# Summing normed rows times keys, and applying the value weights once at the end, in a graph layer's projecting stage

## The chip, the core and the metric

The kernel runs on one core of one Trainium2 chip. The metric is the time on the device in microseconds, and the figure for a kernel is the median of its runs. The engines are named as in the profile: PE (TensorE, matmuls) with PEld (its weight loads), DVE (VectorE), ACT (ScalarE), POOL (GpSimd) and SP (SyncE, which here issues DMAs).

## What is computed

The program has two layers of a graph network on 3125 nodes of 256 features, with 50000 edges. Each layer adds to the nodes a graph convolution and a linear attention, and then a mixture of experts. The change lies in the linear attention of the second layer:

```
q = jnp.einsum('bnc,oc->bno', x, Wq) ...        # 8 heads of 32
kv = jnp.einsum('bnc,oc->bno', x, Wkv) ...      # k and v
q = jax.nn.elu(q) + 1.0
k = jax.nn.elu(k) + 1.0
k_sum = k.sum(axis=2)
D_inv = 1.0 / jnp.maximum(jnp.einsum('bhnd,bhd->bhn', q, k_sum), 1e-06)
context = jnp.einsum('bhnd,bhne->bhde', k, v)
attn = jnp.einsum('bhnd,bhde->bhne', q, context) * D_inv[..., None]
```

Here x is the layer-normed rows of all nodes. `context` is the sum over nodes of key times value, for each head; since v is x times the value weights, the sum over nodes can be taken of key times x and the weights applied to the sum. Beside this, the graph convolution needs two projections of the same rows (x_j and x_i) and two scores made of them (a1 and a2).

## The kernel before

The second layer begins with the stage `project`. The nodes are cut into 25 tiles of 125 rows (`T` = 25; `P` = 125 rows a tile) with 256 features (`D`), which are two halves of 128 (`KD` = 2). The tiles are taken in five rounds (`GR`) of five (`GT`), with one loop over the rounds on each engine; the five tiles of a round are written out. All numbers are fp32, and each matmul of the program is two records in the trace. Every engine has its own queue in program order, and semaphores order them against each other.

For a tile, the work goes like this:

- DVE makes the normed rows (`norm`, L1618) in `xs`, which has a slot per tile of a round.
- PE turns them (`turn`, L1678) into `pT`; ACT copies them to `xT`, to `k.xnT`, and the rows themselves to `k.xn` (`take`, L1588 to L1590).
- PE multiplies: `pJ` (L1704, for x_j), then `pK` and `pV` (L1711, keys and values), and one increment of `kv_mm` follows the last of the value matmuls. Then it turns the next tile, makes `pI` (L1719, for x_i), and after this comes `sums_and_a1` of the tile before: the context sums `pc` (L1687), where the stationary side is the keys and the moving side 257 columns, the values and one column of row validity that gives the key sums; and the score `pA` (L1693).
- DVE makes x_j (L1642, L1648), its score (L1650), and the keys: the low half of elu (L1646), then, behind ACT's exponential (L1606), `kk` (L1653); then x_i (L1656) and the copy of the score of the tile before (`keep_a1`, L1623).
- ACT copies the values and the validity into `vv` (L1602, L1601) ahead of the next tile's `take`.
- POOL adds, once per round, the normed rows and the projection's bias to the residual (L1561, L1563), as soon as ACT has kept the round's five tiles (`kept`).
- SP stores the round's x_j rows.

PE's next round begins with a turn that needs DVE's first norm of the round, and that stands in DVE's queue behind the last `keep_a1` of the round before. After the last round, PE closes the sums with a matmul of zeros (L1726), and DVE copies 8 blocks of 32 × 32 of the context and 8 of the key sums out of PSUM into `k.ctx` (L1664, L1665), whose other places are zero. A barrier follows, and then the stage `aggregate` gathers edge rows with POOL.

## Time and profile before

| | us |
|---|---|
| median of 3 runs | 2570.64 |
| runs | 2566.39 to 2570.81 |
| the profiled execution, its own time | 2563.12 |
| its span, first to last instruction | 2561.4 |
| of the span, the projecting stage | 1283 to 1446 |
| PE busy in 1283 to 1450 | 141.83 |
| DVE busy in 1283 to 1450 | 99.20 |
| ACT busy in 1283 to 1450 | 56.93 |
| POOL busy in 1283 to 1450 | 32.97 |

The profile is of one execution. Its mean granted clock of TensorE is 0.851 over the whole span and 0.93 in this stage, where 1 is 2.4 GHz and 0.5 is 1.2 GHz. Busy times of PE overlap, since matmuls are pipelined, so starts tell its pace better than durations.

### The profile page before, as it was taken

What the parts mean: (1) busy time and instruction counts of PE and PEld (TensorE: products, weight loads), DVE (VectorE), ACT (ScalarE), POOL (GpSimd) and SP (SyncE); (2) the same over time, 40 slices, a digit from 0 to 9 for tenths busy, and PEclk for the clock granted to TensorE, in tenths of its full rate; (3) what the DMA queues carried; (4) which work ended last, traced back from release to release, by engine and by line L of the source; (5) the groups of instructions that cost most, each with busy time, mean ns of one, the idle gap of its engine ahead of it and who ended that gap; (6) DMA issues with size and microseconds to landing.
All of it is one profiled execution on the core that took longest, in us unless ns stands there. A gap on an engine that the chain in (4) does not pass through costs nothing. (4 is left out here: it accounts for less than half of the span.)

```text
span 2561.4 us, 41481 instructions
## 1 busy us (share of the span) xinstructions
PE 1873.0 (73%) x9976; PEld 1471.3 (57%) x9976; DVE 1526.5 (60%) x3628; ACT 1042.2 (41%) x2274; POOL 1555.1 (61%) x1234
## 2 busy tenths in 40 slices
PE   1899877877777884799188776776766509999980
PEld 0677543444433783799177544444443409999980
DVE  8999765555555332466656566666666405666653
ACT  4788500000000232565333355555554205556550
POOL 0566477777777003777412477777775168878866
PEclk9999888777777895899689889889898559999995
DMA  8000233333333102666200233333334136666654
GB/s 348 1 1 1 68 106 105 104 104 104 105 105 101 15 0 92 220 239 236 60 11 21 62 109 108 108 108 108 108 108 82 45 113 248 232 241 235 240 186 149
DMA packets 114677, 303.57 MB, mean 119 GB/s; under 512 B 25364, under 2 KB 64408, under 8 KB 101464
## 3 DMA queue, kind: packets, MB, share of 16 engines
q0 software_dynamic: 50816, 130.72, 18.4%
q1 hardware_dynamic: 44096, 152.25, 16.2%
q10 hardware_dynamic: 19736, 20.29, 2.3%
q8 instruction: 9, 0.15, 0.0%
q14 instruction: 20, 0.16, 0.0%
HBM read 256.59 MB, written 46.57 MB: 118 GB/s over the span
## 5 line engine op out<-in xcount | busy, mean ns | idle before, releaser
L894 PE MATMUL p_part<-edge_rows,one_hot 128*128 128x256 f32 x1664 | 613.1, 484 | 298.3 <-DVE one_hot L744 133.3
L894 PEld LDWEIGHTS p_part<-edge_rows,one_hot 128*128 128x128 f32 x1664 | 321.8, 226 | 552.4 <-DVE one_hot L744 222.2
L665 POOL DMA_INDIRECT edge_rows<-xn_d,gather_idx x416 | 394.0, 947 | 149.6 <-issue 123.1
L665 POOL DMA_INDIRECT edge_rows<-xj_d,gather_idx x416 | 394.1, 947 | 134.1 <-issue 114.5
L1319 POOL TENSOR_TENSOR w_lo_e<-w_raw_early,w_hi_e 128x2048 fp32r<-128x2048 f32 x72 | 332.3, 4633 | 67.2 <-ACT w_hi_e L1282 67.2
L793 DVE TENSOR_TENSOR node_sums<-node_sums,p_part 128x256 f32 x416 | 174.9, 420 | 202.9 <-PE p_part L894 200.0
L673 ACT ACTIVATE gather_idx<-sorted_edges 128x4 int32 (+1 forms) x214 | 42.7, 201 | 506.9 <-PE p_part L894 481.9
L1302 ACT ACTIVATE p_H_e<-p_H_e,bias_e 128x256 f32<-128x256 f32 x384 | 155.8, 444 | 226.9 <-PE p_H_e L1376 226.9
L685 ACT ACTIVATE att<-a_rows,edge_rows 128x128 f32 x416 | 160.9, 399 | 210.3 <-DMA edge_rows<-xj_d,gather_idx 209.0
L744 DVE SCALAR_TENSOR_TENSOR one_hot<-iota_row,sorted_edges,att 128x128 f32<-128x128 f32 x416 | 144.5, 348 | 147.3 <-ACT att L685 135.9
L364 POOL DMA_INDIRECT edges_d<-scatter_rec,scatter_idx x115 | 136.9, 1190 | 150.5 <-ACT scatter_rec L410 122.4
L1374 PE MATMUL p_Y_e<-w_hi_e,h_hi_e 128*128 128x256 f32 x768 | 222.7, 290 | 0.0
L1374 PE MATMUL p_H_e<-x_hi_e,w_hi_e 128*128 128x256 f32 x768 | 214.6, 279 | 5.7 <-POOL w_lo_e L1319 5.7
L1376 PE MATMUL p_H_e<-x_hi_e,w_lo_e 128*128 128x256 f32 x768 | 214.2, 279 | 0.0
L1375 PE MATMUL p_H_e<-x_lo_e,w_hi_e 128*128 128x256 f32 x768 | 214.1, 279 | 0.0
L1375 PE MATMUL p_Y_e<-w_lo_e,h_hi_e 128*128 128x256 f32 x768 | 213.6, 278 | 0.0
L1376 PE MATMUL p_Y_e<-w_hi_e,h_lo_e 128*128 128x256 f32 x768 | 213.6, 278 | 0.0
L793 DVE TENSOR_TENSOR x_res<-x_res,p_part 128x256 f32 x416 | 171.7, 413 | 37.3 <-PE p_part L894 29.7
L582 PE MATMUL p_sorted<-hot_tile,hot_row 128*128 128x416 f32 x828 | 187.2, 371 | 5.9 <-DVE hot_row L512 1.0
L1357 DVE CAST h_hi_e<-p_H_e 128x512 fp32r<-128x512 f32 x192 | 131.5, 685 | 99.7 <-ACT p_H_e L1302 99.7
L582 PEld LDWEIGHTS p_sorted<-hot_tile,hot_row 128*128 128x128 f32 x828 | 143.9, 191 | 52.4 <-DVE hot_row L512 40.9
L747 DVE TENSOR_SCALAR one_hot<-iota_row,sorted_edges 128x128 f32<-128x128 f32 x416 | 148.7, 358 | 32.0 <-issue 31.5
(335 smaller groups left out, 3968.3 us busy)
## 6 DMA issues: line engine op xcount, KB each, us to landing
w_raw_early<-in_f_w SPq DMA_DIRECT2D x78, 1024.0 KB, 5.1
w_raw_e<-in_f_w SPq DMA_DIRECT2D x24, 1024.0 KB, 5.1
rows_e<-rows_d SPq DMA_DIRECT2D x50, 256.0 KB, 2.8
rows_d<-zero_rows SPq DMA_DIRECT2D x24, 512.0 KB, 18.0
y_d<-out_rows_e ACTq DMA_DIRECT2D x48, 256.0 KB, 3.1
edge_rows<-xn_d,gather_idx POOLq DMA_INDIRECT x416, 2.7
edge_rows<-xj_d,gather_idx POOLq DMA_INDIRECT x416, 2.8
bias_e<-in_f_b SPq DMA_DIRECT2D x50, 132.0 KB, 2.3
```

Of the source, the lines that this page charges most:

```text
L582: last = nc.tensor.matmul(pS[i][:, 0:ET], hot_p[j % HS][:, i, :], hot_t[j % HS][:, :], start=False, stop=False)
L665: g.indirect_dma_start(out=rows[:, s, :], out_offset=None, in_=table, in_offset=bass.IndirectOffsetOnAxis(ap=idx[:, s // QT, s % QT:s % QT ...
L685: sc.activation(att[:, s:s + 1, :], k.a1[:, bass.ds(bins[s % H], 1), :], ACT.Sigmoid, bias=rows[:, s, D:D + 1]).then_inc(att_ready, 1)
L744: v.scalar_tensor_tensor(hot[:, s, :], k.iota[:, 0:P], e[:, 0, 1:2], att[:, s, :], ALU.is_equal, ALU.mult).then_inc(hot_ready, 1)
L747: v.tensor_scalar(hot[:, s, :], k.iota[:, 0:P], e[:, 0, 1:2], e[:, 0, 2:3], ALU.is_equal, ALU.mult).then_inc(hot_ready, 1)
L793: v.tensor_tensor(dst, dst, part[s % 4][0:P, 0:D].unsqueeze(1), ALU.add).then_inc(added, 1)
L894: nc.tensor.matmul(part[s % 4][0:P, 0:D], hot[:, s, :], rows[:, s, 0:D], start=True, stop=True).then_inc(summed, 1)
L1302: s.activation(half, half, act, bias=bias[h][:, 2 * q + f:2 * q + f + 1]).then_inc(acted, 1)
L1319: g.tensor_tensor(lo[p][slot][:, :], raw[p][slot], hi[p][slot][:, :].bitcast(F32), ALU.subtract).then_inc(w_lo[p], 1)
L1374: nc.tensor.matmul(out, stationary[0], moving[0], start=first, stop=False)
L1375: nc.tensor.matmul(out, stationary[0], moving[1], start=False, stop=False)
L1376: return nc.tensor.matmul(out, stationary[1], moving[0], start=False, stop=last)
```

## The change

The value projection of each tile is gone: `pV`, `vv` and the semaphore `v_ready`, with ACT's copies. `kv_mm` now follows the key matmuls. The context sums `pc` now have the normed rows `xs` as the stationary side and the keys `kk` as the moving side, 256 columns. The key sums have a PSUM tile of their own, `pS`, made by two matmuls of one column for each tile (keys stationary, row validity moving). Since PE reads `xs` for the sums, `norm` waits until the sums of the same slot one round before are made. At the end the sums are copied to SBUF (`kx`), multiplied with the value weights by four matmuls of 256 columns, and the blocks are copied as before, those of the key sums ahead of it.

```diff
@@ -1533,17 +1533,17 @@
 
         xs, xT = sb("p_rows", [P, GT, D]), sb("p_rowsT", [128, GT, KD, P])
         xj, z, junk = sb("xj", [P, GT, XJW]), sb("xj_z", [P, D]), sb("xj_wa2", [P, D])
-        low, kk, vv = sb("k_low", [P, D]), sb("k_feat", [P, GT, D]), sb("v_rows", [P, GT, D + 1])
+        low, kk = sb("k_low", [P, D]), sb("k_feat", [P, GT, D])
         xi = sb("xi_T", [128, GT, KD, P])
         ba, warm = sb("ba12", [128, 1]), sb("warm", [128, 1])
-        zero = sb("zero_row", [1, D + 1])
-        pT, pJ, pK, pV, pI, pA = (ps(n) for n in ("p_pT", "p_xj", "p_k", "p_v", "p_xi", "p_a1"))
+        zero, kx = sb("zero_row", [1, D]), sb("xk_sums", [128, KD, D])
+        pT, pJ, pK, pI, pA, pS = (ps(n) for n in ("p_pT", "p_xj", "p_k", "p_xi", "p_a1", "p_ksum"))
         pc = [ps(f"p_ctx{i}") for i in range(KD)]
         normed, turned, copied, kept = sem("p_normed"), sem("p_turned"), sem("p_copied"), sem("p_kept")
         init, vec, var_ready, root_ready = sem("p_init"), sem("p_vec"), sem("p_var"), sem("p_root")
         xj_mm, kv_mm, xi_mm, a1_mm, ctx_mm = sem("xj_mm"), sem("kv_mm"), sem("xi_mm"), sem("a1_mm"), sem("ctx_mm")
         xj_max, xi_max, xj_free, z_ready = sem("xj_max"), sem("xi_max"), sem("xj_free"), sem("z_ready")
-        a2_ready, v_ready, low_ready, exp_ready = sem("a2_ready"), sem("v_ready"), sem("low_ready"), sem("exp_ready")
+        a2_ready, low_ready, exp_ready, ctx_out = sem("a2_ready"), sem("low_ready"), sem("exp_ready"), sem("ctx_out")
         k_ready, xi_ready, a1_ready, xj_out, sums = sem("k_ready"), sem("xi_ready"), sem("a1_ready"), sem("xj_out"), sem("p_sums")
 
         with nc.Block() as block:
@@ -1575,7 +1575,7 @@
 
             @block.scalar
             def _(s):
-                one_ahead(s, kept, copied, v_ready, xi_ready, exp_ready)
+                one_ahead(s, kept, copied, xi_ready, exp_ready)
                 norm_root_scalar(s, k, var_ready, root_ready, 1)
                 s.activation(warm[:, :], k.ones[:, 0:1], ACT.Exp)
                 s.wait_ge(init, 5)
@@ -1596,10 +1596,8 @@
                         m = r * GT + t
                         s.wait_ge(kv_mm, m + 1)
                         if t == 0:
-                            s.wait_ge(ctx_mm, 1 + r * GT)
+                            s.wait_ge(ctx_mm, 1 + GT + r * GT)
                             s.wait_ge(a1_mm, 1 + r * GT)
-                            s.activation(vv[:, :, D], k.valid[:, bass.ds(r * GT, GT)], ACT.Copy).then_inc(v_ready, 1)
-                        s.activation(vv[:, t, 0:D], pV[0:P, 0:D], ACT.Copy).then_inc(v_ready, 1)
                         if t + 1 < GT:
                             take(r, t + 1)
                         s.wait_ge(low_ready, m + 1)
@@ -1615,6 +1613,7 @@
 
                 def norm(r, t):
                     one = bass.ds(r * GT + t, 1)
+                    v.wait_ge(ctx_mm, 1 + r * GT + t + 1)
                     v.tensor_scalar(xs[:, t:t + 1, :], k.x[:, one, :], k.mean[:, one], k.rstd[:, one],
                                     ALU.subtract, ALU.mult).then_inc(normed, 1)
 
@@ -1658,18 +1657,25 @@
                         if t:
                             keep_a1(m - 1)
                     keep_a1(r * GT + GT - 1)
-                v.wait_ge(ctx_mm, 1 + T + 1)
+                v.wait_ge(ctx_mm, 1 + GT + T + 1)
+                for i in range(KD):
+                    v.tensor_copy(kx[:, i, :], pc[i][:, 0:D]).then_inc(ctx_out, 1)
+                for h in range(HEADS):
+                    i, q = h * HD // 128, h * HD % 128
+                    v.tensor_copy(k.ctx[q:q + HD, i, 1, q:q + HD], pS[q:q + HD, i:i + 1].broadcast_to([HD, HD]))
+                v.wait_ge(ctx_mm, 1 + GT + T + 2)
                 for h in range(HEADS):
                     i, q = h * HD // 128, h * HD % 128
                     v.tensor_copy(k.ctx[q:q + HD, i, 0, q:q + HD], pc[i][q:q + HD, h * HD:(h + 1) * HD])
-                    v.tensor_copy(k.ctx[q:q + HD, i, 1, q:q + HD], pc[i][q:q + HD, D:D + 1].broadcast_to([HD, HD]))
 
             @block.tensor
             def _(pe):
                 one_ahead(pe, ctx_mm, a1_mm, xi_mm)
+                slots_free(pe, GT, ctx_mm)
                 pe.wait_ge(init, 5)
                 for i in range(KD):
-                    nc.tensor.matmul(pc[i][:, 0:D + 1], k.ones[0:1, :], zero[:, :], start=True, stop=False)
+                    nc.tensor.matmul(pc[i][:, 0:D], k.ones[0:1, :], zero[:, :], start=True, stop=False)
+                nc.tensor.matmul(pS[:, 0:KD], k.ones[0:1, :], zero[:, 0:KD], start=True, stop=False)
 
                 def turn(m, t):
                     pe.wait_ge(normed, m + 1)
@@ -1682,10 +1688,12 @@
                 def sums_and_a1(r, t):
                     m = r * GT + t
                     pe.wait_ge(k_ready, 1 + m + 1)
-                    pe.wait_ge(v_ready, 1 + m + 1 + r + 1)
                     for i in range(KD):
-                        last = nc.tensor.matmul(pc[i][:, 0:D + 1], kk[:, t, i * 128:(i + 1) * 128], vv[:, t, :],
-                                                start=False, stop=False)
+                        nc.tensor.matmul(pc[i][:, 0:D], xs[:, t, i * 128:(i + 1) * 128], kk[:, t, :],
+                                         start=False, stop=False)
+                    for i in range(KD):
+                        last = nc.tensor.matmul(pS[:, i:i + 1], kk[:, t, i * 128:(i + 1) * 128],
+                                                k.valid[:, bass.ds(m, 1)], start=False, stop=False)
                     last.then_inc(ctx_mm, 1)
                     pe.wait_ge(xi_max, m + 1)
                     pe.wait_ge(a1_ready, 1 + m)
@@ -1705,11 +1713,9 @@
                                                     start=i == 0, stop=i == KD - 1)
                         last.then_inc(xj_mm, 1)
                         pe.wait_ge(k_ready, 1 + m)
-                        pe.wait_ge(v_ready, 1 + m + r + (t > 0))
-                        for bank, at in ((pK, 0), (pV, D)):
-                            for i in range(KD):
-                                last = nc.tensor.matmul(bank[0:P, 0:D], xT[:, t, i, :], w["m1_WkvT"][:, i, at:at + D],
-                                                        start=i == 0, stop=i == KD - 1)
+                        for i in range(KD):
+                            last = nc.tensor.matmul(pK[0:P, 0:D], xT[:, t, i, :], w["m1_WkvT"][:, i, 0:D],
+                                                    start=i == 0, stop=i == KD - 1)
                         last.then_inc(kv_mm, 1)
                         if t + 1 < GT:
                             turn(m + 1, t + 1)
@@ -1723,7 +1729,13 @@
                             sums_and_a1(r, t - 1)
                     sums_and_a1(r, GT - 1)
                 for i in range(KD):
-                    last = nc.tensor.matmul(pc[i][:, 0:D + 1], k.ones[0:1, :], zero[:, :], start=False, stop=True)
+                    nc.tensor.matmul(pc[i][:, 0:D], k.ones[0:1, :], zero[:, :], start=False, stop=True)
+                nc.tensor.matmul(pS[:, 0:KD], k.ones[0:1, :], zero[:, 0:KD], start=False, stop=True).then_inc(ctx_mm, 1)
+                pe.wait_ge(ctx_out, KD)
+                for i in range(KD):
+                    for j in range(KD):
+                        last = nc.tensor.matmul(pc[i][:, 0:D], kx[:, j, i * 128:(i + 1) * 128],
+                                                w["m1_WkvT"][:, j, D:2 * D], start=j == 0, stop=j == KD - 1)
                 last.then_inc(ctx_mm, 1)
```

On PE, the tile in slot 2 of a round, before. `p_k` and `p_v` are the keys and values, `p_pT` the turned rows of the next tile, `p_xi` the projection for x_i, `p_ctx` and `p_a` the sums and score of the tile before; ISA and REGISTER_ALU rows work out the values that waits and addresses need:

```order
L1704 MATMUL p_xj<-w_g_W,p_rowsT 128x256 x2
L1708 ISA
L1711 MATMUL p_k<-w_m_WkvT,p_rowsT 128x256 x2
L1711 MATMUL p_v<-w_m_WkvT,p_rowsT 128x256 x2
L1676 ISA
L1678 MATMUL p_pT<-ident,p_rows 128x128 x2
L1719 MATMUL p_xi<-p_rowsT,w_g_W 128x128 x4
L1687 MATMUL p_ctx<-v_rows,k_feat 128x257 x2
L1693 MATMUL p_a<-xi_T,w_g_wa 128x128 x2
```

And the same place after the change:

```order
L1712 MATMUL p_xj<-w_g_W,p_rowsT 128x256 x2
L1717 MATMUL p_k<-w_m_WkvT,p_rowsT 128x256 x2
L1682 ISA
L1684 MATMUL p_pT<-ident,p_rows 128x128 x2
L1725 MATMUL p_xi<-p_rowsT,w_g_W 128x128 x4
L1692 MATMUL p_ctx<-k_feat,p_rows 128x256 x2
L1695 ISA
L1695 MATMUL p_ksum<-row_valid,k_feat 128x1 x2
L1701 MATMUL p_a<-xi_T,w_g_wa 128x128 x2
```

The next turn follows the keys directly, and the two one-column matmuls stand between the sums and the score. On DVE, the end of the stage before (the closing of the loop over rounds, then the first and last of the copies that alternate between context and key sums, 16 in all) and after:

```order
L1630 COMPARE_AND_BRANCH
L1664 COPY mix_ctx<-p_ctx 32x32
L1665 COPY mix_ctx<-p_ctx 32x32
L1664 COPY mix_ctx<-p_ctx 32x32
L1665 COPY mix_ctx<-p_ctx 32x32
```

```order
L1662 COPY xk_sums<-p_ctx 128x256 x2
L1665 COPY mix_ctx<-p_ksum 32x32 x8
L1669 COPY mix_ctx<-p_ctx 32x32 x8
L1549 UNCONDITIONAL_BRANCH
L710 UNCONDITIONAL_BRANCH
```

Two wide copies now come first, the eight of the key sums follow them, and the eight of the context wait for PE's four new matmuls.

## Rows read from the trace of the kernel before

**Rows 1.** Groups of instructions by line, 1283 to 1450 us: count, busy us, mean ns

```profile
L1711 PE MATMUL p_v<-w_m_WkvT,p_rowsT 128*128 128x256 f32 x100 | 26.2, 386 | 0.0
```

**Rows 2.** Timeline of PE, one round: start us, us, what, count, idle before

```profile
1352.70 0.43 PE L1678 MATMUL p_pT<-ident,p_rows 128*128 128x128 f32 x2 [1.49 <-DVE p_rows L1618]
...
1354.64 1.03 PE L1711 MATMUL p_k<-w_m_WkvT,p_rowsT 128*128 128x256 f32 x4
1355.50 1.03 PE L1711 MATMUL p_v<-w_m_WkvT,p_rowsT 128*128 128x256 f32 x4
1356.36 0.38 PE L1678 MATMUL p_pT<-ident,p_rows 128*128 128x128 f32 x2
1356.58 1.06 PE L1719 MATMUL p_xi<-p_rowsT,w_g_W 128*128 128x128 f32 x8
1357.48 1.11 PE L1704 MATMUL p_xj<-w_g_W,p_rowsT 128*128 128x256 f32 x4
1358.88 1.13 PE L1711 MATMUL p_k<-w_m_WkvT,p_rowsT 128*128 128x256 f32 x4 [0.29 <-DVE k_feat L1653]
1359.84 1.03 PE L1711 MATMUL p_v<-w_m_WkvT,p_rowsT 128*128 128x256 f32 x4
...
1370.74 0.38 PE L1678 MATMUL p_pT<-ident,p_rows 128*128 128x128 f32 x2
```

**Rows 3.** Timeline of DVE, the same round

```profile
1356.56 0.42 DVE L1646 TENSOR_SCALAR k_low<-p_k 128x256 f32<-128x256 f32 x1 [1.25 <-PE p_v L1711]
...
1358.32 0.42 DVE L1653 SCALAR_TENSOR_TENSOR k_feat<-p_k,k_feat 128x256 f32<-128x256 f32 x1 [0.53 <-ACT k_feat L1606]
...
1373.03 2.41 DVE L1656 SCALAR_TENSOR_TENSOR xi_T<-xi_T 128x256 f32<-128x256 f32 x1
...
1376.30 2.18 DVE L1648 SCALAR_TENSOR_TENSOR xj<-xj_z 128x256 f32<-128x256 f32 x1
```

**Rows 4.** Timeline of ACT, the same round

```profile
1353.23 0.38 ACT L1588 ACTIVATE p_rowsT<-p_pT 128x256 f32<-128x256 f32 x1 [5.53 <-PE p_pT L1678]
...
1357.03 0.38 ACT L1588 ACTIVATE p_rowsT<-p_pT 128x256 f32<-128x256 f32 x1
...
1357.86 0.42 ACT L1606 ACTIVATE k_feat<-k_low 128x256 f32<-128x256 f32 x1
```

**Rows 5.** Timeline of POOL, the same round

```profile
1372.25 2.90 POOL L1561 TENSOR_TENSOR x_res<-x_res,x_normed 128x1280 f32<-128x1280 f32 x1 [23.84 <-ACT x_normed L1590]
1375.23 2.96 POOL L1563 TENSOR_TENSOR x_res<-x_res,w_m_bp 128x1280 f32<-128x1280 f32 x1
```

**Rows 6.** Timeline of PE in the second routing stage, eight-column matmuls

```profile
2000.47 0.86 PE L1101 MATMUL p_L_r<-w_f_gw,rowsT_r 128*128 128x8 f32 x4
2001.18 0.67 PE L1094 MATMUL p_T_r<-ident,rows_r 128*128 128x128 f32 x2
```

**Rows 7.** Busy us per engine, then granted clock, DMA share, GB/s, same stage

```profile
2000.00:2008.00 8.00, 7.87 (x39) 7.47 (x40) 2.48 (x6) 4.02 (x12) 0.00 (x0) 0.50 0.00 0
```

**Rows 8.** Timeline of PE, starts of rounds 1, 3 and 4 (counted from 0)

```profile
1321.35 0.43 PE L1678 MATMUL p_pT<-ident,p_rows 128*128 128x128 f32 x2 [1.52 <-DVE p_rows L1618]
1322.31 2.08 PE L1704 MATMUL p_xj<-w_g_W,p_rowsT 128*128 128x256 f32 x4 [0.53 <-ACT p_rowsT L1588]
...
1382.48 0.43 PE L1678 MATMUL p_pT<-ident,p_rows 128*128 128x128 f32 x2 [1.49 <-DVE p_rows L1618]
...
1413.95 0.43 PE L1678 MATMUL p_pT<-ident,p_rows 128*128 128x128 f32 x2 [1.49 <-DVE p_rows L1618]
```

**Rows 9.** The line of norm, DVE's sequencer: ns min/median/max

```profile
L1618 DVEq FUSED_REGOPS  x25: 93/93/117, 1288.2 to 1429.7; - x25
```

**Rows 10.** Timeline of PE, then of DVE, end of the stage

```profile
1442.18 1.13 PE L1726 MATMUL p_ctx<-zero_row,ones 1*128 1x257 f32 x4
...
1443.34 0.18 DVE L1664 COPY mix_ctx<-p_ctx 32x32 f32<-32x32 f32 x1 [0.60 <-PE p_ctx L1726]
...
1445.57 0.19 DVE L1665 COPY mix_ctx<-p_ctx 32x32 f32<-32x32 f32 x1
```

## What the change does to the time, predicted from these rows

> **What bounds the kernel now.** I read the groups of instructions of the projecting stage first, then the timelines of its engines over one whole round, then the end of the stage. The change touches nothing outside this stage (1283 to 1446 us), and the next stage starts behind a barrier, so what this stage gains or loses I take to shift the rest as a block.
>
> The groups say that the value projection is 100 matmul records of 26.2 us busy [rows 1]. Busy overlaps, so I don't use that; I use the distance between starts. Four records of 256 columns start 0.86 us before the next group (1355.50 to 1356.36) [rows 2]. So the value projection holds PE for 0.86 us per tile, 25 × 0.86 = 21.6 us in the stage, if PE is what sets the pace.
>
> It does in the middle of a round: no idle time stands at PE from the second tile's k to the last turn (1359.84 to 1370.74) [rows 2]. Two places are different. First, tile 1's k waits for tile 0's k_feat: DVE reads p_k only after `kv_mm`, which today is signalled after the value matmuls (DVE sits 1.25 us waiting on p_v) [rows 2, 3]. Second, the end of each round: from tile 3's xi_T (2.41 us instead of about 0.42) and the next xj (2.18 us), DVE is held while POOL runs its two additions of 2.90 and 2.96 us [rows 3, 5]. POOL starts when ACT has kept tile 4, so that block is tied to tile 4's turn (1370.74), and not to PE's amount of work. The last k_feat, the last context sums and the next round's norm come behind it. Call this the tail; in it PE has idle time to give.
>
> **What is removed.** Per round, turn of tile 0 (1352.70) to turn of tile 4 (1370.74) is 18.04 us, and turn of tile 4 to the next round's first turn (1382.48) is 11.74 us [rows 2, 8].
> - The value matmuls of tiles 0 to 3 lie in the first part: 4 × 0.86 = 3.46 us. Those of tile 4 lie in the tail, where POOL and DVE set the pace: I count nothing for them.
> - ACT loses both copies into v_rows. Tile 1's turn moves up 0.86 us to 1355.50. At the round's first tile the copy of the turned rows comes 0.53 us behind the turn, at tile 1 it comes 0.67 us behind it (1356.36 to 1357.03), since the value copies stand ahead [rows 2, 4]. So k_feat, which follows ACT's exponential (1357.86), and tile 1's k behind it, come 0.86 + 0.14 = 1.00 us sooner. The extra 0.14 us is a gain of the chain and not of PE.
> - Together 3.60 us per round.
>
> **What is added per tile.** Two matmuls of one column, `p_ksum`. A matmul of 256 columns is two records there, so these are four records with a full weight load each. The trace has no one-column matmul of 128 rows. The nearest is the eight-column group of the routing stage: four records start 0.71 us ahead of the next group (2000.47 to 2001.18), at a granted clock of 0.50, the 1.2 GHz level [rows 6, 7]. Their four results are tiny, so that is the weight loads' pace; at 2.4 GHz, where the projecting stage mostly runs, half of it is 0.36 us. Bound from above: the xi group has a weight load for each of eight records in 0.90 us at the high level (1356.58 to 1357.48), so a load takes at most 0.112 us and four at most 0.45 us [rows 2]. Bound from below: nothing, if they were hidden behind longer matmuls. I take 0.36 us. As this is the pace of loads, one column should cost what eight do. The Trainium skill (TensorE: Matmul & The Clock Gate, LDWEIGHTS) puts a load at columns divided by 1.2 ns whatever the moving side, which is 107 ns for 128 columns and by estimate 0.43 us for four; with it the five rounds would save 11.6 us where the row gives 12.6. The rule and both rows say that a narrow matmul isn't free.
>
> Three of these groups lie on the path in each round: tiles 0 and 1 before tile 4's turn, and tile 4's behind the tail (its a1, DVE's keep and the next norm queue behind it). Tiles 2 and 3 fall in the tail's idle time. So a round saves 3.60 − 3 × 0.36 = 2.52 us, and five save 12.6 us (11.3 with 0.45).
>
> **The new wait.** norm waits for the context sums of the same slot one round before. keep_a1 of that slot already waited for later PE work, so it never blocks; it costs DVE's sequencer an instruction. The nearest is 93 ns [rows 9]. At a round's first norm it is on the path: 0 to 0.1 us, taken as 0.1, 0.5 us in all. Elsewhere norm is done before PE wants it; if that cover failed by 0.1 us in each of 20 tiles it would be 2 us.
>
> **The end.** Before: closing matmuls (1442.18, 1.13 us), then 16 copies of DVE from 1443.34 to 1445.57 + 0.19 = 1445.76, 2.42 us [rows 10]. After, in sequence: one closing matmul of two columns, about 0.2; two copies of 256 columns from PSUM, 2 × 0.42 = 0.84 [rows 3]; PE's wait for them, about 0.15; eight records of 256 columns, 2 × 0.86 = 1.73; their way out to DVE, 0.2 (1356.36 to 1356.56) [rows 2, 3]; less the eight copies of the key sums, 1.21, which now lie beside PE. 0.2 + 0.84 + 0.15 + 1.73 + 0.2 − 1.21 = 1.9; I take 2.0 us, 1.6 to 2.4. At the lower clock level those eight records would take 1.7 us more. The opening matmul of `p_ksum` is hidden by the first norm.
>
> **The sum.** −12.6 + 0.5 + 2.0 = −10.1 us. The profiled execution took 2563.12 us, which gives 2553.0; it lies 7.5 us under the median of the runs (2570.64; 2566.39 to 2570.81), so the median's forecast is 2560.5 us. About 0.2% (5 us) is what a measurement of this kernel can tell from no change.
>
> **Rivals.**
> 1. *The clock takes part of it back.* Rounds last 31.35 and 31.47 us when they begin with PE at the lower level (the first group of xj takes 2.08 us) and 29.78 when not: 1.6 us a time, in two of the four later rounds [rows 2, 8]. With more PE idle in the tail the drop could come in all four, and at the end: +3.2 + 1.7, so −5.2 us, 2565.4. For it: the idle stretch grows. Against: by the sum above the idle stretch grows by only some 0.3 us, and with other round lengths the drops can also become fewer (−3.2, 2557.3). 12% for the bad half.
> 2. *The weight loads don't follow the clock*: 0.71 us for four at the high level too. A round saves 3.60 − 2.13 = 1.47; −7.4 + 2.5 = −4.9, 2565.7. Against: the xi group's 0.112. 3%.
> 3. *Narrow matmuls hide entirely*: 5 × 3.60 − 2.5 = −15.5, 2555.1. Against: the eight-column row. 4%. By the Trainium skill (TensorE: Matmul & The Clock Gate, Back-to-back issue gap) 1 to 64 columns take about 60 cycles, 25 ns at 2.4 GHz, which by estimate is 0.10 us for four and −14; the routing stage's 0.18 us per record does not show that rule where each matmul has its own weights.
> 4. *Slower: the narrow matmuls don't overlap at all.* Each would load, run and drain alone, at the whole duration of a record, 386 ns [rows 1]: 4 × 0.386 = 1.54 per tile, a round loses 3 × 1.54 − 3.60 = 1.03, in all +5.1 + 2.5 = +7.6, 2578. It turns to a loss from (18.0 − 2.5) / 15 = 1.03 us per tile, 0.26 per record. Against: the eight-column records are 0.18 apart at half the clock. 4%.
> 5. *The rounds are held elsewhere* (the tail starts by something that I take for PE, so the gain is that of tiles 0 and 1 alone, 1.00 + 0.86 less one narrow group, 1.50 per round): −7.5 + 2.5 = −5.0, 2565.6. Against: no idle at PE between those tiles. 7%.
>
> **How the numbers follow.** 70% for the forecast, with its own range of 2557 to 2564 from the bounds above and the spread of the runs before (4.4 us). Faster by over 0.2%: the forecast, nearly all of it, rival 3, and half of 1, 2 and 5: 0.80. The other half is within 0.2%, as is a forecast met by an unlucky median: 0.15. Slower: 0.05. The range reaches to rivals 1, 2 and 5 above and nearly to rival 3 below: 2555 to 2567.
>
> **What would show it.** Turn 0 to turn 4 in a round without the low level: 18.04 − 3.60 + 0.72 = 15.2 us; turn 4 to the next first turn 11.74 + 0.36 + 0.1 = 12.2. The p_ksum group 0.36 us ahead of p_a. DVE's xi_T and xj still of over 2 us beside POOL. From the closing matmul to the last copy 5.6 us where it was 3.58. Wrong it would be if p_ksum took over 0.5, if turn 4 to turn 0 shrank or grew by over 1 us, or if a stage outside this one changed its length by over 2 us.

## The result, and where the time went

| | us |
|---|---|
| changed kernel, median of 6 runs (2552.86 to 2560.55) | 2554.51 |
| kernel before, median of 6 runs (2566.21 to 2570.81) | 2566.57 |
| changed to before | 0.9950, interval 0.9937 to 0.9963 |
| so the change is worth, by the medians (by the ratio's interval) | −12.1 (−9.5 to −16.2) |
| forecast: change, and time | −10.1, 2560.5 (2555 to 2567) |

The kernel became faster by more than the 0.2% that can be told. The direction and the account of PE's work hold; the time lies 0.5 us below the range, because the kernel before was taken at too high a level and the clock's share in the change was left out. The three further runs of the kernel before put its median at 2566.57 and not at 2570.64, so 4.1 of the 6.0 us between forecast and result are in the level from which I counted, and 2.0 are in the change.

The profiled execution took 2560.55 us with a span of 2558.8, only 2.6 us under the span before. That doesn't show the gain: this execution was 4.7 us later than the one before at the stage's first turn, where nothing was changed, and lost 0.9 us more in the second layer's gathers and 3.6 us behind them. The stage itself, from its first turn to the next stage's first gather, took 158.1 us before (1289.02 to 1447.09) and 146.2 after (1293.73 to 1439.97): −11.8 us, which is the timed gain.

PE in a round of the changed kernel (start, duration, engine, line, operation, what it writes and reads, count, idle before); it answers to [rows 2]:

```profile
1352.81 0.43 PE L1684 MATMUL p_pT<-ident,p_rows 128*128 128x128 f32 x2 [1.51 <-DVE p_rows L1617]
...
1354.74 1.03 PE L1717 MATMUL p_k<-w_m_WkvT,p_rowsT 128*128 128x256 f32 x4
1355.60 0.38 PE L1684 MATMUL p_pT<-ident,p_rows 128*128 128x128 f32 x2
...
1357.80 1.13 PE L1717 MATMUL p_k<-w_m_WkvT,p_rowsT 128*128 128x256 f32 x4
1358.77 0.39 PE L1684 MATMUL p_pT<-ident,p_rows 128*128 128x128 f32 x2
...
1360.75 0.50 PE L1695 MATMUL p_ksum<-row_valid,k_feat 128*128 x4
1361.12 0.69 PE L1701 MATMUL p_a<-xi_T,w_g_wa 128*128 128x128 f32 x4
1361.64 1.03 PE L1712 MATMUL p_xj<-w_g_W,p_rowsT 128*128 128x256 f32 x4
...
1367.97 0.38 PE L1684 MATMUL p_pT<-ident,p_rows 128*128 128x128 f32 x2
...
1376.52 1.13 PE L1692 MATMUL p_ctx<-k_feat,p_rows 128*128 128x256 f32 x4 [1.14 <-DVE k_feat L1652]
...
1380.05 0.43 PE L1684 MATMUL p_pT<-ident,p_rows 128*128 128x128 f32 x2 [1.51 <-DVE p_rows L1617]
```

From the turn of tile 0 to that of tile 4 it is 15.16 us where it was 18.04, and from there to the next round's first turn 12.08 where it was 11.74: 27.24 for 29.78. The turn of tile 1 now follows k directly. Tile 1's k comes 4.99 us after the first turn (6.18 before). `p_ksum` starts 0.37 us ahead of `p_a`, and `p_a` holds PE for 0.52 us (1361.12 to 1361.64). In the kernel before, `p_a` held it for 0.44 us:

```profile
1372.72 0.61 PE L1693 MATMUL p_a<-xi_T,w_g_wa 128*128 128x128 f32 x4
1373.16 1.03 PE L1704 MATMUL p_xj<-w_g_W,p_rowsT 128*128 128x256 f32 x4
```

ACT and DVE in the same round, to be laid beside [rows 3] and [rows 4]:

```profile
1356.02 0.39 ACT L1588 ACTIVATE p_rowsT<-p_pT 128x256 f32<-128x256 f32 x1 [1.72 <-PE p_pT L1684]
...
1356.87 0.42 ACT L1604 ACTIVATE k_feat<-k_low 128x256 f32<-128x256 f32 x1
```

```profile
1355.80 0.42 DVE L1645 TENSOR_SCALAR k_low<-p_k 128x256 f32<-128x256 f32 x1 [0.38 <-PE p_k L1717]
...
1357.32 0.42 DVE L1652 SCALAR_TENSOR_TENSOR k_feat<-p_k,k_feat 128x256 f32<-128x256 f32 x1 [0.29 <-ACT k_feat L1604]
...
1370.21 2.41 DVE L1655 SCALAR_TENSOR_TENSOR xi_T<-xi_T 128x256 f32<-128x256 f32 x1
...
1373.46 2.20 DVE L1647 SCALAR_TENSOR_TENSOR xj<-xj_z 128x256 f32<-128x256 f32 x1
```

DVE reads p_k 0.20 us after the turn that follows the key matmuls starts (1355.60); ACT copies tile 1's turned rows 0.42 us after that turn, with no value copies ahead of it. And POOL, as in [rows 5]:

```profile
1369.43 2.91 POOL L1561 TENSOR_TENSOR x_res<-x_res,x_normed 128x1280 f32<-128x1280 f32 x1 [21.30 <-ACT x_normed L1590]
1372.42 2.97 POOL L1563 TENSOR_TENSOR x_res<-x_res,w_m_bp 128x1280 f32<-128x1280 f32 x1
```

POOL starts 1.46 us after the turn of tile 4, and DVE's two operations over SBUF rows last 2.41 and 2.20 us beside it, as before.

Round 1 begins at the lower clock level, and is the only later round that does; before, two did [rows 8]:

```profile
1323.88 0.44 PE L1684 MATMUL p_pT<-ident,p_rows 128*128 128x128 f32 x2 [1.53 <-DVE p_rows L1617]
1324.85 2.03 PE L1712 MATMUL p_xj<-w_g_W,p_rowsT 128*128 128x256 f32 x4 [0.53 <-ACT p_rowsT L1588]
```

The end of the stage, PE and then DVE, to be laid beside [rows 10]:

```profile
1432.94 1.12 PE L1732 MATMUL p_ctx<-zero_row,ones 1*128 1x256 f32 x4
1433.91 0.27 PE L1733 MATMUL p_ksum<-zero_row,ones 1*128 1x2 f32 x2
1435.03 1.99 PE L1737 MATMUL p_ctx<-w_m_WkvT,xk_sums 128*128 128x256 f32 x8 [0.85 <-DVE xk_sums L1662]
```

```profile
1434.22 0.76 DVE L1662 COPY xk_sums<-p_ctx 128x256 f32<-128x256 f32 x2 [0.71 <-PE p_ksum L1733]
1434.89 1.58 DVE L1665 COPY mix_ctx<-p_ksum 32x32 f32<-32x32 f32 x8
1437.06 1.59 DVE L1669 COPY mix_ctx<-p_ctx 32x32 f32<-32x32 f32 x8 [0.59 <-PE p_ctx L1737]
```

From the closing matmul to the last copy (1437.06 + 1.59) it is 5.71 us, where it was 3.58.

The stage's sum, each part from the two traces: round 0 −2.2 us, the four later rounds −2.54 each (by work; round 1, low in both, gave −2.4), the end +2.1 (from the last turn of tile 4 to the first gather 17.52 for 15.10, of which 0.3 belongs to the tail as in the other rounds), and one low start fewer, −1.6. In all −2.2 − 4 × 2.54 + 2.1 − 1.6 = −11.9.

### The profile page after: what moved, and what is told of

It is laid out like the page before. It is cut to its first block and busy times, and to the rows that moved or that the text cites. A ratio compares the mean times of both kernels' runs of the same rounds, so it can differ in the third digit from the quotient of the medians.

```text
span 2558.8 us, 41447 instructions
## 1 busy us (share of the span) xinstructions
PE 1869.4 (73%) x9988; PEld 1470.4 (57%) x9988; DVE 1531.5 (60%) x3630; ACT 1034.1 (40%) x2244; POOL 1552.7 (61%) x1234
## 5 line engine op out<-in xcount | busy, mean ns | idle before, releaser
L744 DVE SCALAR_TENSOR_TENSOR one_hot<-iota_row,sorted_edges,att 128x128 f32<-128x128 f32 x416 | 144.8, 348 | 148.1 <-ACT att L685 137.5
L793 DVE TENSOR_TENSOR x_res<-x_res,p_part 128x256 f32 x416 | 172.0, 413 | 36.6 <-PE p_part L894 28.5
```

The costliest lines, as they stand in the source:

```text
L744: v.scalar_tensor_tensor(hot[:, s, :], k.iota[:, 0:P], e[:, 0, 1:2], att[:, s, :], ALU.is_equal, ALU.mult).then_inc(hot_ready, 1)
L793: v.tensor_tensor(dst, dst, part[s % 4][0:P, 0:D].unsqueeze(1), ALU.add).then_inc(added, 1)
```

## Experiments

Each was timed on one chip against the kernel before in the same session. The stage column is from the trace: first turn to the next stage's first gather. Low starts are counted over the four later rounds, by the time from the first turn to that of tile 4 against the same kernel's shortest (for e3, which has no other, against e7's 15.16); the clock is the mean granted one from the second round's turn to the end of the stage.

| run | to before (interval) | stage, us | later rounds, us | low | clock |
|---|---|---|---|---|---|
| before | 1 | 158.1 | 31.4, 29.8, 31.5 | 2 | 0.97 |
| changed | 0.9950 (0.9937 to 0.9963) | 146.2 | 28.9, 27.2, 27.2 | 1 | 0.99 |
| e1, the same again | 0.9958 (0.9944 to 0.9971) | 146.0 | 28.8, 27.2, 27.2 | 1 | 0.99 |
| e2, no one-column matmuls | 0.9948 (0.9935 to 0.9962) | 150.0 | 28.8, 27.1, 28.3 | 3 | 0.85 |
| e3, no POOL additions | 0.9947 (0.9934 to 0.9961) | 145.1 | 27.4, 27.5, 27.5 | 4 | 0.93 |
| e4, before without values | 0.9947 (0.9933 to 0.9960) | 143.9 | 28.3, 28.8, 28.7 | 3 | 0.90 |
| e5, POOL by tiles | 0.9952 (0.9939 to 0.9965) | 145.2 | 27.9, 28.5, 26.2 | 3 | 0.93 |
| e6, column of ones | 0.9952 (0.9939 to 0.9964) | 144.8 | 28.8, 28.7, 25.9 | 2 | 0.90 |
| e7, e3 with filling | 0.9926 (0.9913 to 0.9939) | 138.2 | 25.8, 25.8, 25.8 | 0 | 1.00 |
| e8, one-column matmuls twice | 0.9992 (0.9983 to 1.0001) | 155.2 | 30.0, 28.6, 30.3 | 3 | 0.96 |
| e9, before with filling | 0.9989 (0.9980 to 0.9998) | 155.7 | 29.8, 29.8, 29.8 | 0 | 1.00 |
| e10, changed with filling | 0.9947 (0.9933 to 0.9961) | 145.1 | 27.2, 27.2, 27.2 | 0 | 1.00 |
| e11, early signal alone | 1.0004 (0.9993 to 1.0014) | 158.4 | 31.5, 29.8, 31.5 | 2 | 0.97 |
| e12, all that helped | 0.9895 (0.9879 to 0.9912) | 129.1 | 24.1, 24.1, 24.0 | 0 | 0.99 |

The later rounds shown are rounds 1, 2 and 3, turn to turn. The fourth has no next turn; its low start shows in its time to tile 4.

**The changed kernel again (e1).** No edit.

> The changed kernel once more, unchanged. My account is that the projecting stage alone became shorter (158.1 to 146.2 us from its first turn to the next stage's first gather, 11.8 us), and that the differences of the first profiled execution outside it (4.7 us later at the stage's start, 3.4 us lost in the second experts stage) belong to that one execution. So: stage 146 us, give or take 1.6 us for each round that begins at the lower clock level; the rest of the span within some us of before, and of another sign or size than in the first profile; 0.9950 to 0.9955 of before. Rival: the change costs 3 us or more in other stages each time, so the timed gain would be near 3 us (0.999) and the same stages would be longer again.

Measured: 0.9958, 10.8 us; the stage took 146.0 us, and the execution was 10.1 us shorter in its span than the profiled one before. What lay outside the stage in the first profile is gone: the part behind the second layer's gathers, which had been 598.3 us, is 594.2 (594.7 before). So the change is in the stage, and the rival that it costs 3 us elsewhere falls.

**The signal alone (e11).** In the kernel before:

```diff
-                        s.wait_ge(kv_mm, m + 1)
+                        s.wait_ge(v_mm, m + 1)
...
-                        for bank, at in ((pK, 0), (pV, D)):
+                        for bank, at, done in ((pK, 0, kv_mm), (pV, D, v_mm)):
...
-                        last.then_inc(kv_mm, 1)
+                            last.then_inc(done, 1)
```

> The kernel before with only one part of the change: the signal on which DVE starts the keys follows the key matmuls, and ACT's value copies wait for a signal of their own. DVE's first step of the keys comes 0.86 us sooner. I expect no gain: ACT's exponential still stands behind the copies of the next tile's turned rows, and that turn comes behind the value matmuls, so k_feat and tile 1's k don't move (k at 6.18 us after the first turn), 0 to 0.3 us per round. Rival: the signal is what held the keys, tile 1's k comes 0.5 us sooner and the rounds gain as much, 2.6 us in all.

The timelines of PE, ACT and DVE of this run, from a round's first turn:

```profile
1353.78 0.43 PE L1679 MATMUL p_pT<-ident,p_rows 128*128 128x128 f32 x2 [1.49 <-DVE p_rows L1619]
...
1359.95 1.13 PE L1712 MATMUL p_k<-w_m_WkvT,p_rowsT 128*128 128x256 f32 x4 [0.29 <-DVE k_feat L1654]
```

```profile
1358.93 0.42 ACT L1607 ACTIVATE k_feat<-k_low 128x256 f32<-128x256 f32 x1
```

```profile
1356.78 0.42 DVE L1647 TENSOR_SCALAR k_low<-p_k 128x256 f32<-128x256 f32 x1 [0.38 <-PE p_k L1712]
...
1359.39 0.42 DVE L1654 SCALAR_TENSOR_TENSOR k_feat<-p_k,k_feat 128x256 f32<-128x256 f32 x1 [1.39 <-ACT k_feat L1607]
```

DVE starts the keys at 1356.78, 3.00 us after the turn (3.86 before), and then waits 1.39 us for ACT's exponential, which starts 5.15 us after it (5.16 before). Tile 1's k comes at 6.17 (6.18). The 27 us that DVE waited for p_v in the stage were worth nothing by themselves; what moves the keys is that ACT and the next turn come sooner when the values are gone.

**The removal alone (e4).** The kernel before without value matmuls; the context is then a sum over ones in place of values:

```diff
+                g.memset(vv[:, :, :], 1.0).then_inc(init, 1)
...
-                            s.activation(vv[:, :, D], k.valid[:, bass.ds(r * GT, GT)], ACT.Copy).then_inc(v_ready, 1)
-                        s.activation(vv[:, t, 0:D], pV[0:P, 0:D], ACT.Copy).then_inc(v_ready, 1)
...
-                        for bank, at in ((pK, 0), (pV, D)):
+                        for bank, at in ((pK, 0),):
```

PE's waits for these copies (`v_ready`) go with them.

> The kernel before with the value matmuls and ACT's copies of values taken out and nothing put in their place (the context is summed over ones in place of values). This is the removal alone. If the value matmuls of four of five tiles lie on the path and the tail is tied to tile 4's turn: turn 0 to turn 4 is 14.3 us in place of 18.04, turn 4 to the next first turn stays within 0.2 of 11.74, and five rounds save 5 x 3.8 = 19 us (0.9926). If PE were the pace throughout: 25 x 0.865 = 21.6 us or more, and turn 4 to the next turn 0.9 shorter (0.9916).

The work account is right to 0.1 us where PE stays at the high level: turn 0 to turn 4 is 14.28 us, in the last round, and turn 4 to the next turn 11.65, in round 1.

```profile
1404.26 0.43 PE L1677 MATMUL p_pT<-ident,p_rows 128*128 128x128 f32 x2 [1.49 <-DVE p_rows L1617]
...
1418.54 0.38 PE L1677 MATMUL p_pT<-ident,p_rows 128*128 128x128 f32 x2
```

No round of this run has both. In the other later rounds 2.2 to 2.8 us come back on the way to tile 4, and in the tails of rounds 0 and 2 another 1.2 and 0.7. The kernel gains 13.6 us where its rounds at the high level would give 19.

**What the one-column matmuls cost (e2, e8).** e2 leaves them out; the key sums stay zero, so the divisor is the constant 1e-6. e8 makes them twice, so the key sums are doubled:

```diff
-                    for i in range(KD):
+                    for i in (0, 1, 0, 1):
                         last = nc.tensor.matmul(pS[:, i:i + 1], kk[:, t, i * 128:(i + 1) * 128],
```

> The changed kernel without the one-column matmuls of each tile (the key sums are left at zero, so the attention's divisor is wrong). It prices those matmuls. If they cost their four weight loads at 0.445 us per tile and three of the five tiles of a round have them on the path, this is 5 x 3 x 0.445 = 6.7 us faster than the changed kernel, some 18.7 us under before (0.9927). If the eight-column row at half price holds (0.36), 5.4 us. If all five tiles count, 11.1 us (0.991). If they are hidden, 0.

> The changed kernel with the one-column matmuls made twice per tile (the key sums are doubled). Work account: 0.445 us more per tile, on the path in three of five tiles: rounds of 28.5 to 28.6, 6.7 us slower than the changed kernel. The last tiles' tail has 1.1 us of idle, which holds the two further groups (0.9). Clock account: PE is busier, so no more lower-level starts than in the changed kernel (one after round 0).

PE in e8:

```profile
1359.52 0.95 PE L1695 MATMUL p_ksum<-row_valid,k_feat 128*128 x8
1360.33 0.69 PE L1701 MATMUL p_a<-xi_T,w_g_wa 128*128 128x128 f32 x4
1360.85 1.03 PE L1712 MATMUL p_xj<-w_g_W,p_rowsT 128*128 128x256 f32 x4
```

Eight records stand 0.81 us ahead of `p_a` and it holds PE for 0.52: 0.445 us for each group of four, at the high level, as the weight loads of the xi group do. Undisturbed rounds: 28.58 with two groups, 27.24 with one, and three groups of 0.445 are the difference, 1.34. In e2 an undisturbed stretch to tile 4 is 14.27, 0.89 less than 15.16, and its one undisturbed tail 11.63, 0.45 less than 12.08. So the price per tile and the three places on the path are shown in both directions. The timed runs don't show it (and behind the stage e2 computes with other values, so its stage is what compares): e2's stage is 150.0 us, 4 us longer than that of the changed kernel with 6.7 us less work in it, since its clock is 0.85:

```profile
1317.00:1438.00 121.00, 102.60 (x534) 87.10 (x534) 79.26 (x198) 36.54 (x123) 23.44 (x8) 0.85 0.06 22
```

(The columns: stretch in us, its length, busy us and count of PE, PEld, DVE, ACT and POOL, then the granted clock, the DMA share and GB/s.) The same row of the changed kernel has 0.99:

```profile
1324.00:1440.00 116.00, 101.16 (x617) 88.73 (x618) 78.84 (x197) 36.56 (x123) 23.47 (x9) 0.99 0.07 23
```

Of the 4 us, 3.1 are at the end of the stage (from the last turn of tile 4 to the first gather 20.66 for 17.52). There the clock had fallen behind a hole of 2.03 us ahead of the last context sums, which is 1.14 in the changed kernel, and the matmuls with the value weights took 3.78 us for 1.99, at a granted clock of 0.50:

```profile
1426.60 1.47 PE L1692 MATMUL p_ctx<-k_feat,p_rows 128*128 128x256 f32 x4 [2.03 <-DVE k_feat L1652]
...
1431.99 3.78 PE L1734 MATMUL p_ctx<-w_m_WkvT,xk_sums 128*128 128x256 f32 x8 [0.85 <-DVE xk_sums L1662]
```

e8 had three low starts, against the expectation that more work would have no more of them than one. Its stage is 8.9 us longer than that of the changed kernel: 5 × 1.34 = 6.7 of work, and two more low starts.

**What holds the tail (e3, e5).** e3 leaves out both of POOL's additions, so the residual lacks the normed rows and the bias. e5 makes them for each tile, 50 small ones in place of 10:

```diff
-                for r in range(GR):
-                    x = k.x[:, r * GT:(r + 1) * GT, :]
-                    g.wait_ge(kept, 1 + 2 * GT * (r + 1))
...
+                for m in range(T):
+                    x = k.x[:, m, :]
+                    g.wait_ge(kept, 1 + 2 * (m + 1))
```

> The changed kernel without POOL's two additions per round (the residual lacks the normed rows and the projection's bias). If the tail of a round is set by DVE held beside POOL, xi_T and xj fall from 2.4 and 2.2 to 0.42 us, the last context sums follow PE's other work without a hole (1.14 us idle plus 0.17 of start now), and five rounds save 5 x 1.3 = 6.5 us against the changed kernel: 18.6 under before (0.9928). If PE's own work sets the tail, 0 to 1 us.

> The changed kernel with POOL's two additions made for each tile in place of each round (50 operations of 256 columns in place of 10 of 1280; the same result). If DVE waits beside POOL only as long as one POOL operation runs, its xi_T and xj operations take at most about 1 us and the tail loses about what it lost without POOL's additions: turn 4 to the next turn 10.7 to 11 us where the changed kernel has 12.08. What the clock makes of it is the second question: without POOL's additions all four later rounds began at the lower level and turn 0 to turn 4 grew from 15.16 to 16.8, so the rounds were no shorter (27.5 against 27.2). Clock account: the same here, rounds of 27.0 to 27.5 and the kernel within 0.1% of the changed one. If the low level came from something else in that run: rounds of 26.0, 6 us faster than the changed kernel.

In both, turn 4 to the next turn is 10.67 us in place of 12.08: the tail was held by DVE beside POOL, at 1.4 us per round. DVE in e5, the tail's xj and xi_T:

```profile
1366.58 0.42 DVE L1646 SCALAR_TENSOR_TENSOR xj<-xj_z 128x256 f32<-128x256 f32 x1
...
1367.79 0.43 DVE L1654 SCALAR_TENSOR_TENSOR xi_T<-xi_T 128x256 f32<-128x256 f32 x1
```

And in both the time came back. e5's later rounds take 27.9, 28.5 and 26.2 us, where 27.0 to 27.5 was expected. In e3 all four later rounds begin at the lower level, turn 0 to turn 4 is 16.8 where it was 15.16, and the rounds are 27.5 us:

```profile
1371.51 0.43 PE L1677 MATMUL p_pT<-ident,p_rows 128*128 128x128 f32 x2 [1.51 <-DVE p_rows L1610]
1372.48 1.95 PE L1705 MATMUL p_xj<-w_g_W,p_rowsT 128*128 128x256 f32 x4 [0.53 <-ACT p_rowsT L1581]
```

```profile
1316.00:1433.00 117.00, 106.35 (x614) 92.51 (x614) 66.18 (x198) 36.84 (x123) 0.00 (x0) 0.93 0.07 23
```

**The clock by itself (e7, e9, e10).** Three more matmuls of 256 columns at the end of a round, results unused, in the hole of 1.7 us (start to start, 1371.30 to 1372.97 in e7 below; the profile calls 1.5 of it idle) before the next turn; in e3's kernel (e7), the kernel before (e9) and the changed kernel (e10):

```diff
                     sums_and_a1(r, GT - 1)
+                    pe.wait_ge(kept, 1 + (r * GT + GT) * 2)
+                    for _ in range(3):
+                        nc.tensor.matmul(pT[:, 0:D], w["g1_W1"][:, 0, 0:128], w["g1_W1"][:, 0, :],
+                                         start=True, stop=True)
```

> The kernel without POOL's additions, and with three more matmuls of 256 columns at the end of each round (1.3 us, results unused), in the 1.7 us in which PE otherwise waits for DVE's norm. They delay nothing by themselves. Clock account: PE busy in that hole keeps the high level, turn 0 to turn 4 goes back from 16.8 to 15.2, rounds of 25.9, and the four rounds that began low gain 1.6 each: 6.5 us under the run without the filling. If the level has nothing to do with that hole: no change, or 0.1 us per round more.

> The kernel before with three more matmuls of 256 columns at the end of each round (results unused), in the hole before the next round's first turn. Clock account: the two later rounds that began at the lower level (31.4 and 31.5 us) take 29.8 like the others, 3.3 us less; the last round's filling stands ahead of the closing matmuls and costs 1.3. Stage 158.1 to 156.1, some 2 us faster than before (0.9992). Rival: no change of the rounds, 1.3 us slower.

> The changed kernel with the same filling. With both kernels kept at the high level the difference of the stages is that of the work alone: rounds of 27.24 after against 29.78 before, 5 x 2.5 less 2.1 for the end, 10.5 us between this run and the filled kernel before, where the unfilled ones differ by 11.8. Its own gain on the changed kernel: one low start, 1.7, less 1.3 at the end. If the change had gained by work what the first comparison showed, the two filled kernels would differ by 11.8 as well.

PE in e7, from the filling to the next round, and the clock:

```profile
1371.30 1.46 PE L1726 MATMUL p_pT<-w_g_W 128*128 128x256 f32 x6
1372.97 0.43 PE L1677 MATMUL p_pT<-ident,p_rows 128*128 128x128 f32 x2 [0.21 <-DVE p_rows L1610]
1373.93 1.13 PE L1705 MATMUL p_xj<-w_g_W,p_rowsT 128*128 128x256 f32 x4 [0.53 <-ACT p_rowsT L1581]
```

```profile
1321.00:1431.00 110.00, 103.36 (x639) 90.96 (x638) 66.00 (x198) 36.83 (x123) 0.00 (x0) 1.00 0.07 25
```

The turn comes 10.67 us after that of tile 4, as in e3, so the filling delays nothing, and xj takes 1.13 us where it took 1.95. All later rounds of the three filled kernels are at the high level. e7's stage is 6.9 us shorter than e3's (6.5 expected; the timed gain went from 0.9947 to 0.9926, with intervals that just overlap), e9's 2.4 shorter than before's (2.0 expected):

```profile
1326.00:1449.00 123.00, 110.93 (x628) 96.33 (x628) 77.61 (x196) 42.97 (x145) 23.49 (x8) 1.00 0.06 22
```

With the clock held in the later rounds of both kernels the stages are 155.7 and 145.1 us: the change by work alone is 10.6 us, where 10.5 was expected. In the timed runs e10 is 0.9947 and e9 0.9989 of the same kernel before, 10.8 us apart.

**Other key sums (e6), and all together (e12).** The keys become the stationary side, and the normed rows with a column of ones the moving side, which gives the key sums without a matmul of their own; the sums are turned once at the end:

```diff
+                g.memset(xs[:, :, D:D + 1], 1.0).then_inc(init, 1)
...
-                        nc.tensor.matmul(pc[i][:, 0:D], xs[:, t, i * 128:(i + 1) * 128], kk[:, t, :],
-                                         start=False, stop=False)
-                    for i in range(KD):
-                        last = nc.tensor.matmul(pS[:, i:i + 1], kk[:, t, i * 128:(i + 1) * 128],
-                                                k.valid[:, bass.ds(m, 1)], start=False, stop=False)
+                        last = nc.tensor.matmul(pc[i][:, 0:D + 1], kk[:, t, i * 128:(i + 1) * 128], xs[:, t, :],
+                                                start=False, stop=False)
```

> The changed kernel with the key sums made another way: the keys are the stationary side of the context sums and the moving side is the normed rows with a column of ones (257 columns), so that no one-column matmul is needed; at the end the sums are turned by four transposes and multiplied by 128-column blocks of the value weights, with ACT taking half of the copies. Work account: 5 x 3 x 0.445 = 6.7 us faster than the changed kernel, rounds of 25.9. Clock account: as in the run without one-column matmuls, where PE was at the lower level for 27 us of the stage, most of the 6.7 comes back; rounds of 27 to 28.5 and 0 to 3 us gained.

> All that helped, together: key sums from a column of ones in the moving rows, POOL's additions tile by tile, and the filling at the end of each round. Nothing is left out of the computation. Work account: turn 0 to turn 4 14.3 to 14.7 us, turn 4 to the next turn 10.3, rounds of 24.6 to 25.0 without low starts; stage of 134 to 136 us where the changed kernel has 146.2, so 10 to 12 us faster than the changed kernel and 0.9915 of before. If the filling doesn't hold the level here, rounds of 26.5 and 0.994.

e6 has the undisturbed round of 25.9 us once, and loses the rest in two rounds of 28.8 and 28.7, so its stage is 1.4 us shorter than the changed kernel's:

```profile
1314.00:1430.00 116.00, 98.24 (x536) 83.98 (x536) 78.74 (x194) 37.80 (x127) 23.41 (x8) 0.90 0.07 24
```

e12 adds e5's additions and the filling. Its later rounds are 24.05 us and its stage 129.1, where 24.6 to 25.0 and 134 to 136 were expected. The tail without one-column matmuls is 9.37 us, shorter than expected, since three of their groups stood in it once POOL no longer did (10.67 − 3 × 0.445 = 9.34). PE in e12, from the turn of tile 4 to the next round's, and the clock:

```profile
1357.43 0.38 PE L1695 MATMUL p_pT<-ident,p_rows 128*128 128x128 f32 x2
...
1363.79 1.03 PE L1703 MATMUL p_ctx<-p_rows,k_feat 128*128 128x257 f32 x4
...
1365.13 1.46 PE L1741 MATMUL p_pT<-w_g_W 128*128 128x256 f32 x6
1366.80 0.43 PE L1695 MATMUL p_pT<-ident,p_rows 128*128 128x128 f32 x2 [0.21 <-DVE p_rows L1625]
```

```profile
1318.00:1421.00 103.00, 96.06 (x564) 81.78 (x562) 66.73 (x194) 38.26 (x129) 33.10 (x40) 0.99 0.08 26
```

e12 takes 2536.1 us against 2564.2 of the kernel before: 0.9895, some 27 us, more than twice what the change gives. With its interval (0.9879 to 0.9912) it also lies clear of the changed kernel (0.9937 to 0.9971 in both comparisons). A kernel with e12's work and without its filling wasn't run, so how much of the gain is the filling's is not shown.

## Why the prediction was right and where it failed

- **What bounds the stage**: right. PE paces the middle of a round, the tail is tied to tile 4's turn. e3 and e5 show the tail's cause, e4 that the fifth tile's value matmuls are worth at most 0.1 us.
- **Removal, 3.60 us per round**: 3.85 in e4 (29.78 less 14.28 and 11.65). Of the 0.25 more, 0.09 is in the tail. The rest is in tile 1's wait for keys: I kept 0.53 us from a turn to ACT's copy, which is the row after idle time; between tiles it is 0.42, and k follows k_feat by 0.48 us and not 0.56. Where the 0.09 in the tail comes from is not shown: e4 lacks the value matmuls, ACT's copies and PE's wait for them all at once, and e11, which keeps all three, has 11.74 as before.
- **One-column matmuls, 0.36 us per tile**: 0.445 measured. The eight-column row at half price missed the load that follows the group: it stands ahead of `p_a`, which takes 0.52 in place of 0.44. The upper bound from the xi group (0.45) was the price. The Trainium skill (TensorE: Matmul & The Clock Gate, LDWEIGHTS) puts a load at its columns divided by 1.2 ns, by estimate 107 ns for 128 columns and 0.43 us for four, and the trace agrees (0.445). The floor of 25 ns for 1 to 64 columns (the Trainium skill, TensorE: Matmul & The Clock Gate, Back-to-back issue gap), which the prediction took beside rival 3, is given there for a matmul by itself; these, each with its own weights, are 0.11 us apart.
- **A round, 2.52 less 0.1**: 2.54 at the high level. The two errors above, +0.25 and −0.26, cancel, so the nearness of the sum is luck.
- **The new wait, 0.1 us per round**: idle ahead of the first norm went from 0.44 to 0.46 us and the two norms from 0.73 to 0.76, so at most 0.05; e4's undisturbed round and three groups of 0.445 already make 27.26 of the 27.24.
- **The end, 2.0 us**: 2.13, with parts that were off and cancel: the eight context copies took 1.59 where half of the sixteen was 1.21, the two wide copies and PE's wait 0.81 (1434.22 to 1435.03) where 0.99 was counted.
- **The clock**: mis-sized. The likeliest case had no term for it, and the rival gave its bad half 12% and the good half no chance of its own, though the text named −3.2. The changed kernel has one low start where the one before has two, in both of its traces: −1.6 us.
- **The level: this is the step that failed.** "The median's forecast is 2560.5 us" took the median of three runs as the kernel's level, with 7.5 us between it and the profiled execution. The same kernel's median was 2566.57 over six runs, and 2563.89, 2568.04 and 2564.18 in the three later sessions. The forecast change on 2566.57 gives 2556.5, inside the range. (The measured change on 2570.64, 2558.5, would lie inside too: the miss needs both, and the level is the larger part, 4.1 us to 2.0.) The range had the spread of three runs (4.4 us) in words, but its lower end was set by rival 3 alone, without adding the level's own spread to it.

Of the rivals, 2 to 4 are out by the price of the loads, and rival 5 by the 2.9 us that turn 0 to turn 4 lost in a round, where it had 1.50. Rival 1 didn't decide this change, but it is what decides the next ones: in e2 to e6 the stage fell short of its removed work by some 4 to 11 us. That this is the clock is shown for e3 by e7; for the others it rests on their granted clocks (0.85 to 0.93).

## What to carry to other kernels

Read the pace of PE from starts at the same clock level, price a narrow matmul with its own weights by its weight loads and not by its columns, and ask which part of a loop has PE waiting for something else, since work removed there is worth nothing. When work is taken off PE, look at the granted clock of the changed stretch before judging the edit: without POOL's additions the five rounds had 7 us less to do and the stage lost 1.1, and the rest showed only when the hole ahead of a round was filled with unused matmuls. A forecast of an absolute time needs the spread between sessions in both ends of its range.

## What the runs showed of the hardware

- The granted clock fell at the start of a round, when PE had been idle for 1.5 us before the turn and 0.5 us after it, in some rounds and not in others: in 24 of 40 later rounds of the ten traces without filling. Nothing but the filling, with the wait ahead of it, differs between e3 and e7, and in the 16 later rounds of the four filled kernels it didn't fall. One low start costs 1.4 to 1.7 us on the way to tile 4 in the kernel before, the changed one, e3 and e8, and 1.6 to 2.8 in e2, e4, e5 and e6. In e2, e4 and e6, PE is also idle for 2.0 us ahead of the last context sums of a round, where the kernel before has 1.3 and the changed one 1.1, and behind that hole the clock fell in some rounds too, at 0.7 to 1.3 us a tail (e2: 12.9 and 12.8 us for 11.6). Which rounds are hit is not a matter of how busy PE is on the whole: twice the one-column matmuls had three, once had one, none had three again. What decides stays open.
- DVE operations that read two rows from SBUF (xi_T, xj) lasted 2.2 to 2.4 us beside a POOL addition of 2.9 us, and 0.42 beside none; k_feat and the copy of p_a, which read PSUM, kept their 0.42 and 0.34 us beside the same additions (at 1369.69 and 1372.54 in the changed kernel). The two held operations ended 0.3 us after POOL's addition did (1372.62 after 1372.34, 1375.66 after 1375.39). With POOL's operations cut to 0.7 and 1.0 us, a DVE norm beside one of them took 0.82 us for 0.41 near the round's start, and turn 0 to turn 4 was 15.57 for 15.16.
